# A transformer forward on one core: how the first FFN's table decoding is spread over its steps

## The edit

In `UNITS_BLOCK` the lists of blocks 4 to 7 get other numbers (the sums stay 19; blocks 8 to 10 are unchanged). In ScalarE's step `table_high` goes behind the high part of the product and behind the conversion of the next block's second half. In VectorE's step one unit is issued directly behind the product in steps where a chunk begins too, ahead of `add_down` (not in steps that begin a block). In a step that has a `table_low`, up to two of the step's units (the next block's masks, units 0 and 1) are issued ahead of it.

```diff
--- before.py
+++ after.py
@@ -418,7 +418,7 @@
         CODES_READ = 16
         UNITS_FIRST = 3
         UNITS_TURN = [8, 8, 10, 9, 10, 9, 10, 7]
-        UNITS_BLOCK = [[2], [4, 4, 4, 4, 3], [4, 3, 5, 4, 3], [4, 3, 4, 4, 4], [5, 5, 4, 5], [5, 4, 5, 5],
+        UNITS_BLOCK = [[2], [2, 5, 4, 3, 5], [3, 3, 5, 3, 5], [5, 3, 5, 5, 1], [5, 6, 3, 5], [5, 4, 5, 5],
                        [4, 4, 4, 4, 3], [4, 4, 4, 4, 3]]
         UNITS_STEP = sum(UNITS_BLOCK, [])
         UNITS_STEP += [0] * (NSTEP - len(UNITS_STEP))
@@ -1327,14 +1327,14 @@
                 p = f % 2
                 if not (isinstance(s, int) and s == 0):
                     silu(g, f, c)
-                if s - 1 in made_in_step:
-                    table_high(made_in_step[s - 1])
                 act.wait_ge(mul_done, s + 1)
                 if not (isinstance(s, int) and s < 2):
                     act.wait_ge(d_done, steps_before(g, f, c))
                 nc.scalar.copy(hs_of(s, p)[0], hf_of(s, p)).then_inc(h_hi, 1)
                 if s and s in begun_in_step:
                     convert(2 * begun_in_step[s] + 1)
+                if s - 1 in made_in_step:
+                    table_high(made_in_step[s - 1])
                 if s + 1 in begun_in_step:
                     convert(2 * begun_in_step[s + 1])
 
@@ -1777,16 +1777,20 @@
                 u, units = step_unit[s], UNITS_STEP[s]
 
 
-                if before is not None:
-                    add_down(*before)
-                elif units and s not in begun_in_step:
+                if units and s not in begun_in_step:
                     lut_units(u, 1)
                     u += 1
                     units -= 1
+                if before is not None:
+                    add_down(*before)
                 dve.wait_ge(h_hi, s + 1)
                 nc.vector.tensor_tensor(hs[1][:, p, :], hf_of(s, p), hs_of(s, p)[0].bitcast(F32),
                                         ALU.subtract).then_inc(h_lo, 1)
                 if s - 1 in made_in_step:
+                    masks = min(2, units)
+                    lut_units(u, masks)
+                    u += masks
+                    units -= masks
                     table_low(made_in_step[s - 1])
                 lut_units(u, units)
```

## The program it belongs to

```python
x = x + ffn0(attention0(x, cond))        # layer 0
x = x + ffn1(adapter_linear(x, itok))    # layer 1
# attention0: 16 heads, softmax over 64 keys, projections Wq Wk Wv Wo
# ffn0, width 1376; each weight matrix is a table of 16 values looked up by an index:
def ghost_linear(x, idx, lut):
    return einsum('bsh,oh->bso', x, lut[idx])
h = silu(ghost_linear(x, gate_idx, lut)) * ghost_linear(x, up_idx, lut)
ffn0 = ghost_linear(h, down_idx, lut)
# ffn1: the tokens with the highest router scores go through attention and a gated MLP
```

## Where the time went without the edit

| What | Value |
|---|---|
| Median of 3 runs (lowest to highest) | 887.41 us (883.5 to 890.85) |
| Profiled execution, own time | 884.23 us |
| Its span, first to last instruction | 882.4 us |
| Mean granted TensorE clock | 0.992 of full speed |
| Busy in the span: TensorE / VectorE / ScalarE | 96% / 76% / 43% |
| Gate and up products of the first FFN (L837) | 576 + 384 matmuls, 137.1 + 89.7 us busy |

### One profiled run, no edit

The page is one execution under the profiler, slowest core; times in us unless marked ns, Lnnn a source line. Parts: engine busy times, 40 slices in busy tenths (PEclk is TensorE's granted clock), DMA queues, the critical chain, the costliest instruction groups (busy, mean ns, idle before and its releaser), DMA issues.

```text
span 882.4 us, 13669 instructions
## 1 busy us (share of the span) xinstructions
PE 851.5 (96%) x5384; PEld 714.3 (81%) x5384; DVE 668.4 (76%) x825; ACT 377.4 (43%) x829; POOL 8.7 (1%) x14
## 2 busy tenths in 40 slices
PE   7899999999999999989999999999999999997997
PEld 7899999989878788877878888888888445886996
DVE  6798897898898998799998885534553777877764
ACT  6776877668742222122221212222221112776562
POOL 1000000000000000000000000000001000000000
PEclk9999999999999999999999999999999999998999
DMA  7101201211534101010010101002736533621000
GB/s 278 43 26 67 62 30 43 67 43 36 198 96 178 36 0 36 1 36 18 18 36 1 55 0 61 1 0 105 294 115 239 198 145 143 285 97 48 1 0 24
DMA packets 26162, 69.79 MB, mean 79 GB/s; under 512 B 3200, under 2 KB 11776, under 8 KB 24064
## 3 DMA queue, kind: packets, MB, share of 16 engines
q1 hardware_dynamic: 25632, 67.53, 21.2%
q0 software_dynamic: 480, 1.57, 0.5%
HBM read 55.98 MB, written 13.11 MB: 78 GB/s over the span
## 4 chain that ended last, share of the span: by engine, by line
PE 72%; DVE 14%; ACT 6%; DMA 4%; issue 2%; SPq 1%; POOL 0%; DVEq 0%; ACTq 0%
PE PS L837 22%; PE PS L894 10%; PE PS L1033 6%; PE PS L1141 6%; PE PS L974 4%; PE PS L674 4%; PE PS L736 4%; ACT prob L1233 4%; PE PS L1153 2%; PE PS L1078 2%; PE PS L785 2%; DMA h_dram<-h_tile 1%; PE PS L750 1%; DVE spare L1549 1%; PE PS L775 1%
## 5 line engine op out<-in xcount | busy, mean ns | idle before, releaser
L837 PE MATMUL PS<-ys,wtabA 128*128 (+1 forms) x576 | 137.1, 394 | 3.8 <-DVE hf L1752 3.3
L837 PEld LDWEIGHTS PS<-ys,wtabA 128*128 128x128 f32 x576 | 108.7, 190 | 28.1 <-issue 4.7
L1309 ACT ACTIVATE sg<-PS 128x512 f32<-128x512 f32 x42 | 25.1, 598 | 185.1 <-PE PS L837 185.1
L837 PE MATMUL PS<-ys,wtabB 128*128 (+1 forms) x384 | 89.7, 389 | 0.0
L837 PEld LDWEIGHTS PS<-ys,wtabB 128*128 128x128 f32 x384 | 72.1, 188 | 15.0
L674 PE MATMUL PS<-xs,w_sb 128*128 128x256 f32 x672 | 82.3, 284 | 0.1
L674 PEld LDWEIGHTS PS<-xs,w_sb 128*128 128x128 f32 x672 | 80.9, 192 | 1.4 <-issue 1.4
L1233 ACT ACTIVATE prob<-prob,negmax 128x64 f32<-128x64 f32 x256 | 62.9, 337 | 9.0 <-DVE negmax L1693 9.0
L894 PE MATMUL PS<-hs,wtabA 128*128 128x512 f32 x272 | 66.5, 389 | 0.0
L1752 DVE TENSOR_TENSOR hf<-sg,PS 128x512 f32<-128x512 f32 x42 | 29.2, 696 | 42.4 <-PE PS L837 22.3
L894 PEld LDWEIGHTS PS<-hs,wtabA 128*128 128x128 f32 x272 | 51.1, 188 | 10.6
(11 more groups left out here) (229 smaller groups left out, 1445.9 us busy)
## 6 DMA issues: line engine op xcount, KB each, us to landing
idx_raw<-in_idx SPq DMA_DIRECT2D x22, 384.0 KB, 3.1
y_dram<-yc SPq DMA_DIRECT2D x8, 512.0 KB, 3.8
y_raw<-y_dram SPq DMA_DIRECT2D x4, 1024.0 KB, 9.2
h_dram<-h_tile SPq DMA_DIRECT2D x16, 256.0 KB, 2.0
out_rows<-out_tile SPq DMA_DIRECT2D x16, 256.0 KB, 2.1
wo_sb<-in_wo SPq DMA_DIRECT2D x1, 4096.0 KB, 13.3
wg_sb<-in_wgate SPq DMA_DIRECT2D x2, 2048.0 KB, 9.1
wu_sb<-in_wup SPq DMA_DIRECT2D x4, 1024.0 KB, 8.1
```

What stands on the lines that cost most here:

```text
L837: mm = nc.tensor.matmul(PS[:, 4 + 2 * (f % 2) + q, :], w[a][:, q * D + k * P:q * D + (k + 1) * P], ys[b][:, k, bass.ds(c * CF, CF)], start ...
```

## Expected

TensorE's waits for VectorE's late product in the first FFN were taken as the bound; 5.94 + 1.56 + 1.54 = 9.04 us off the 887.41 us median gave 878.4 us, range 874 to 885.

## Measured

Change in run time: -1.0%.

Six runs of the changed kernel have a median of 875.44 us (874.64 to 877.43), six of the kernel before 883.55 us (882.27 to 890.85). The ratio, estimated from all these runs, is 0.9899, with a 95% interval from 0.988 to 0.9918: 1.0% faster. The two medians divided give 0.9908, a difference of 8.1 us. The forecast was 878.4 us, which is 0.9898 of the 887.41 us that stood as the median then; three more runs brought that median down, and the kernel before had medians of 884.68, 886.89 and 885.96 beside the later runs, so the ratio is what to compare.

The account below looks back on a forecast made before the run.

Parts of the forecast that it names:

- The ceiling of 10.1 us: First FFN: the most a never-late VectorE can give back, from TensorE's waits at steps 3, 6, 18, 21 and 24.
- The formula: Gate and up blocks needing the preceding step's product: a product L us late delays the block by L - 1.01 us.
- The sum: Whole forecast gain: 5.94 us from steps 6, 18, 21, 24, plus 1.56 and 1.54 at step 3, 9.04 us.
- the chain for step 16: VectorE's step 16, from product to next product: 8.11 us instead of 8.76, with masks ahead of `table_low`.
- The unit ahead of `add_down`: Nine steps: fills VectorE's idle 1.34 us; cost taken as 0, with 2.8 us lost as the other bound.
- Masks ahead of `table_low`: Table steps: masks cover `table_high`; without them `table_low` would idle 1.4 us in each of seven steps.
- The clock: Step 3: a shorter wait keeps TensorE's clock up, giving 1.67 - 0.13 = 1.54 us; bounds 0 and 1.67.
- the three short waits: TensorE's earlier waits of 0.49 to 1.40 us, which left the block at 5.73 to 5.76 us.
- a second fall in longer runs: Rival, 20%: step 18's wait also costs the clock in a run, another 1.67 us back; gain 10.7 us, 876.7.
- Carried to the end: After the first FFN everything is started by what came before it, so the shift lasts to the end.
- VectorE a little late: Rival, 25%: steps 16 to 23 each take 0.2 us more, two waits come back; gain 6.2 us, 881.2.
- Codes late: Rival, 6%: index loads queued behind larger transfers hold unit 0 in eight steps; slower, 898 us.

Follow-up runs that it names:

- the second profile: The kernel before, profiled again with no edit: stage 350.59 us.
- the last experiment: Changed kernel with block 3's rounding behind the split of y and ScalarE's split copy ahead of the second copy: stage 340.57 us, median 875.42, ratio 0.9874.
- the kernel without masks: Changed kernel with table_high ahead of the high part again and no masks ahead of table_low: stage 341.65 us, ratio 0.9897.
- the step 17 experiment: Changed kernel with counts 5, 7, 2, 5 for block 7, one conditional copy moved into step 17: stage 341.96 us, ratio 0.9905.
- the second set: Both kernels timed once more with no edit, beside their second profiles: ratio 0.9897 (0.9876 to 0.9918).

## Looking back

### Why the prediction held, point by point

**The bound.** TensorE waited for VectorE's product at five named steps; nothing else held it in this stage but the 0.2 us ahead of its last down product, which is the same in every version. All five were in the second profile within 0.2 us. The ceiling of 10.1 us, added up from the five waits, was reached by the last experiment: 350.7 - 340.6 = 10.1.

**The formula.** Delay = L - 1.01 was tested both ways: 2.62 us of idle time for a calculated 2.55, and 0.31 for 0.33 in the kernel without masks.

**The sum.** 9.04 us predicted for the stage, 9.10 and 9.00 measured in the two pairs of profiles. Its terms: waits at 6, 18, 21 and 24 all gone; 0.76 and 0.74 us left at step 3 for a calculated 0.75; the clock kept there. The lateness behind it came out too: counted in steps of 8.16 us from step 15's product, which was on time, the product of step 20 (409.68) is 0.27 us late, that of 22 (426.77) 1.04 and that of 23 (434.35) 0.46, for 0.3, 1.1 and 0.5 in the prediction. The 0.6 that step 22 was to give back is not added up there; its five units at the prediction's own prices make 7.25 us, 0.9 given back, and the trace has 7.58 (426.77 to 434.35, with 0.21 idle for the high part). And the chain for step 16 adds up to 8.09, not 8.11, since the masks end at 2.06 + 1.34 = 3.40.

**The unit ahead of `add_down`** was taken at 0 cost, with 2.8 as the other end. 0 was right here, and the 2.2 us gained alone came through the idle time that it fills. The reason given, that nobody needs `h_lo` for over 5 us, was too wide: with one copy and `add_down` ahead of it the product has about 1.6 us of room. The queue is strictly in order in every row read, as the Trainium skill says in TensorE: Matmul & The Clock Gate (table of specifications), and the step 17 experiment is the one in which that order costs something.

**Masks ahead of `table_low`.** The step came to 8.17 us for 8.11, with waits of 0.69 us where 0.76 were calculated. What I did not say is that beside the counts and the early unit this part is worth nothing net: it gives 0.45 us at step 24 and takes 0.45 at step 3. The prediction priced the stay at step 3 and not the choice behind it.

**The clock.** 1.54 us for it was the term that I took by the three short waits, and it came in: in none of the profiles was a wait this short in the first FFN followed by a slow block. The base of the term was less firm. The kernel before lost the clock at step 3 in both profiles, but with the early unit alone it kept it there after 2.12 us and lost it at step 18. In TensorE: Matmul & The Clock Gate, Part 1 (The HAM clock gate), the Trainium skill has activity as what lifts the throttle; the blocks seen here agree in direction (in this stage no wait under 1.8 us was followed by a slow block), but among the longer waits length alone doesn't sort them.

The rival built on it, a second fall in longer runs, stays open. Both profiles of the kernel before have one fall in the stage. But the long executions do go with a low clock: of the 39 runs of the kernel before beside the last two sets of experiments, the 12 with a mean granted clock of 0.989 or less took 887.7 to 890.6 us, the 18 with 0.992 or more 882.4 to 886.2. The twelve runs of the changed kernel had 0.990 to 0.995. None of the long executions was profiled, so where they lose isn't shown. Two things speak against the rival. In the set beside the changed kernel's second profile none of the 11 runs of the kernel before was under 0.990, and the ratio was 0.9897 there too. And from the granted clock of stretches of 4 us I estimate that the thirteen profiles lost nothing to the clock ahead of the stage, 1.7 us or nothing in it, and 2.4 to 7.5 behind it.

**"Carried to the end"** holds within the scatter of the rest of the kernel, nearly 5 us over thirteen profiles; a fall of the clock behind the wait at L1033 makes up 1.7 of it. That scatter, absent from the prediction, is most of why the profiled execution read 877.4 for a predicted 875.2: 1.6 us behind the stage, 0.7 ahead of it.

**The time.** 878.4 is 0.3% above 875.44. The base explains that and more: I put the gain on a median of three runs, which three more brought down by 3.86 us, while the medians moved by 8.1 us where 9.0 were forecast (8.6 in the second set). The ratio, 0.9898 forecast and 0.9899 measured, doesn't depend on that one median. That the two agree to 0.0001 is luck: the interval is 0.004 wide, and the ratio still depends on how many long executions fell among the runs of either kernel.

**Rivals.** VectorE a little late: no wait came back at 18 to 24. Codes late: in step 16 the masks stood idle 0.14 us, from 378.14 + 0.60 to 378.88, and no mask waited longer at any other block, so the index loads landed in time.

### What to carry over

Count an engine's work between two deadlines, not over the stage: the same 19 instructions per block cost 0 or 4.5 us by where they stand, and only one step in three had a deadline that tight; seven units in step 17 ran into a looser one. Fill a wait ahead of a long instruction with a short one whose successors have room, and price that room with everything that queues behind it. When several edits remove the same lateness their gains don't add (7.3, 2.2 and 2.9 us alone, 9.1 together; the 7.3 and the 2.9 both hold the 1.5 us of the clock), so look at whether the last of them is still needed.

### What was not expected of the hardware

Whether TensorE's clock falls after a wait isn't decided by the wait's length alone. Waits of 1.89, 2.13, 2.31 and 2.62 us were followed by a block of 7.27 to 7.37 us, the granted clock being 0.50 where it was read (1.2 GHz of 2.4); waits of 1.76, 2.12, 2.33 and 2.36 by one of 5.72 to 5.73. In two profiles of the same kernel it was the same wait both times; with the early unit alone it was another. Behind the stage, at L1033, waits of 2.0 to 2.5 us were followed by a fall in six profiles of seven, those of 1.4 to 1.8 in none of six. What decides it stays open; a slow block costs 1.6 us, so a wait of about 2 us is worth removing for more than its own length.

Each restart after a wait costs 0.12 to 0.16 us in the block behind it (5.72 to 5.76 against 5.60 at full clock), and the bracket understates the delay by 0.16 us: five waits cost about 1.4 us that no idle column shows.
